# Down product of the experts in split one-pass products, and their weight split on three engines

## The edit

The down weights are split too, and `hid` is split in a high part (a copy by ScalarE) and a low part (a subtraction by GpSimd); the down product becomes three one-pass products, three pairs after the up products. The high parts of weights and of the input are now copies by ScalarE. The weights are split in three chunks of columns (2, 4 and 11 pairs): the high parts by ScalarE, the low parts by VectorE for two chunks and by GpSimd for the third. In `setup`, tiles that only the setup uses are placed so that their space is free afterwards (not shown).

```diff
@@ -973,7 +971,7 @@
 def experts(nc, k):
 
     NB, G = k.NB, k.NB // 2
-    LAG = 2
+    LAG, SLOTS = 3, 5
     ctx = ExitStack()
     with ctx:
         sem = lambda n: k.ctx.enter_context(nc.semaphore("b_" + n))
@@ -982,13 +980,13 @@
         hT = [sb(f"hT{s}", [P, GROUP]) for s in range(2)]
 
         hparts = [[sb(f"h{n}{s}", [P, GROUP], F32R) for n in ("high", "low")] for s in range(2)]
-        spill = sb("spill", [P, GROUP])
-        wparts = [[sb(f"w{m}{n}", [P, (PAIRS + 1) * P], F32R) for n in ("high", "low")] for m in "gu"]
-        wscaled, wspill = sb("wscaled", [P, P]), sb("wspill", [P, P])
+        wparts = [[sb(f"w{m}{n}", [P, (PAIRS + 1) * P], F32R) for n in ("high", "low")] for m in "gud"]
         cT = [sb(f"cT{s}", [3 * NEXP, GROUP], BF16) for s in range(2)]
         act_g = sb("act_g", [P, 2, GROUP])
         gu = sb("gu", [P, 2, GROUP])
-        hid = sb("hid", [P, LAG + 1, GROUP])
+        hid = sb("hid", [P, 2, GROUP])
+        hidp = [sb(f"hid{n}", [P, SLOTS, GROUP], F32R) for n in ("high", "low")]
+        slot_of = lambda s, p: (NP * s + p) % SLOTS
         grp = lambda n: sb(n, [P, TILES, NGROUP])
         full = lambda n: sb(n, [P, TILES, NEXP])
         score, sfc, eq, pre, wts = (full(n) for n in ("score", "sfc", "eq", "pre", "wts"))
@@ -1004,11 +1002,14 @@
         ps_cT = ps_ln[0:3 * NEXP, 0:GROUP // 2].bitcast(BF16)
         ps_col = ps_ln[:, 0:TILES]
         ln = norm_parts(sem, sb, "ln")
-        h_ready, low_done, wsplit_done, logits, sig_done, cparts_ready, cT_ready, cT_done = (
-            sem(n) for n in ("h", "hlow", "wsplit", "logits", "sig", "cparts", "cT", "cTdone"))
-        guc, silu_done, hid_done, down_done, x_done, steps, psteps = (
-            sem(n) for n in ("guc", "silu", "hid", "down", "x", "steps", "psteps"))
+        h_ready, high_done, low_done, whigh_done, wsplit_done, logits, sig_done, cparts_ready, cT_ready, cT_done = (
+            sem(n) for n in ("h", "hhigh", "hlow", "whigh", "wsplit", "logits", "sig", "cparts", "cT", "cTdone"))
+        guc, silu_done, hid_done, hhigh_done, hlow_done, down_done, x_done, steps = (
+            sem(n) for n in ("guc", "silu", "hid", "hidhigh", "hidlow", "down", "x", "steps"))
         NP = PAIRS + 1
+        WCUT = (0, 2, 6, NP)
+        wcols = [slice(a * P, b * P) for a, b in zip(WCUT, WCUT[1:])]
+        chunk = lambda p: sum(p >= c for c in WCUT[1:])
         block = ctx.enter_context(nc.Block())
 
         def bodies(eng, route_all, body, finish):
@@ -1058,8 +1059,8 @@
 
                 pe.wait_ge(hid_done, NP * i + p + 1)
                 w = slice(p * P, (p + 1) * P)
-                if first:
-                    pe.wait_ge(wsplit_done, p + 1)
+                if first and p in WCUT:
+                    pe.wait_ge(wsplit_done, chunk(p) + 1)
                 if p == 0:
                     pe.wait_ge(low_done, i + 1)
                 for ps, (whigh, wlow) in ((ps_g, wparts[0]), (ps_u, wparts[1])):
@@ -1072,41 +1073,55 @@
                     last = nc.tensor.matmul(ps_c[(p + s) % 2][:], k.sele[:, w], cT[s][:], start=True, stop=True)
                 last.then_inc(guc, 1)
 
-            def down(i, p):
-                pe.wait_ge(hid_done, NP * i + p + 3)
+            def down(i, s, p):
+                pe.wait_ge(hhigh_done, NP * i + p + 1)
+                pe.wait_ge(hlow_done, NP * i + p + 3)
                 if p == 0:
                     pe.wait_ge(x_done, i + 1)
-                nc.tensor.matmul(ps_out[:], k.wd[:, p * P:(p + 1) * P], hid[:, p % (LAG + 1), :],
-                                 start=(p == 0), stop=(p == NP - 1)).then_inc(down_done, 1)
+                (whigh, wlow), (high, low) = wparts[2], hidp
+                w, slot = slice(p * P, (p + 1) * P), slot_of(s, p)
+                for j, (wp, hp) in enumerate(((whigh, high), (wlow, high), (whigh, low))):
+                    last = nc.tensor.matmul(ps_out[:], wp[:, w], hp[:, slot, :],
+                                            start=(p == 0 and j == 0), stop=(p == NP - 1 and j == 2))
+                last.then_inc(down_done, 1)
 
             def body(i, s, first=False, last=False):
                 between = {} if last else {0: centre, 2: var, 4: spread, 6: route, 16: turn}
                 for p in range(NP):
                     up(i, s, p, first)
                     if p >= LAG:
-                        down(i, p - LAG)
+                        down(i, s, p - LAG)
                     elif not first:
-                        down(i - 1, NP + p - LAG)
+                        down(i - 1, 1 - s, NP + p - LAG)
                     if p in between:
                         between[p](i + 1, 1 - s)
 
             def finish(i):
                 for p in range(NP - LAG, NP):
-                    down(i, p)
+                    down(i, 1, p)
 
             bodies(pe, route_all, body, finish)
 
         @block.gpsimd
         def _(pool):
-            ch = Chain(pool, psteps)
-            for p in range(NP):
-                w = slice(p * P, (p + 1) * P)
-                for (high, low), whole in zip(wparts, (k.wg, k.wu)):
-                    ch.link(nc.gpsimd.tensor_scalar(wscaled[:], whole[:, w], SPLIT, None, ALU.mult))
-                    ch.link(nc.gpsimd.tensor_tensor(wspill[:], wscaled[:], whole[:, w], ALU.subtract))
-                    ch.link(nc.gpsimd.tensor_tensor(high[:, w], wscaled[:], wspill[:], ALU.subtract))
-                    last = nc.gpsimd.tensor_tensor(low[:, w], whole[:, w], high[:, w].bitcast(F32), ALU.subtract)
-                last.then_inc(wsplit_done, 1)
+            pool.wait_ge(whigh_done, 3)
+            w = wcols[2]
+            for (high, low), whole in zip(wparts, (k.wg, k.wu, k.wd)):
+                last = nc.gpsimd.tensor_tensor(low[:, w], whole[:, w], high[:, w].bitcast(F32), ALU.subtract)
+            last.then_inc(wsplit_done, 1)
+
+            def low_part(i, s, p):
+
+                pool.wait_ge(hhigh_done, NP * i + p + 1)
+                slot = slot_of(s, p)
+                nc.gpsimd.tensor_tensor(hidp[1][:, slot, :], hid[:, (p + s) % 2, :], hidp[0][:, slot, :].bitcast(F32),
+                                        ALU.subtract).then_inc(hlow_done, 1)
+
+            pool.sem_inc(hlow_done, 2)
+            with pool.Fori(0, G // 2) as i:
+                for s in range(2):
+                    for p in range(NP):
+                        low_part(2 * i + s, s, p)
 
         @block.scalar
         def _(act):
@@ -1129,20 +1144,40 @@
                 act.wait_ge(cT_ready, i + 1)
                 nc.scalar.copy(cT[s][:], ps_cT).then_inc(cT_done, 1)
 
+            def high_h(i, s):
+                act.wait_ge(h_ready, i + 1)
+                nc.scalar.copy(hparts[s][0][:], hT[s][:]).then_inc(high_done, 1)
+
+            def high_hidden(i, s, p):
+
+                act.wait_ge(hid_done, NP * i + p + 3)
+                act.wait_ge(down_done, NP * i + p + 1)
+                nc.scalar.copy(hidp[0][:, slot_of(s, p), :], hid[:, (p + s) % 2, :]).then_inc(hhigh_done, 1)
+
             def route_all(i, s):
-                for f in (scale_square, deviation, shift, score_all, turn):
+                for w in wcols:
+                    for (high, low), whole in zip(wparts, (k.wg, k.wu, k.wd)):
+                        last = nc.scalar.copy(high[:, w], whole[:, w])
+                    last.then_inc(whigh_done, 1)
+                    if w is wcols[1]:
+                        scale_square(i, s)
+                for f in (deviation, shift, high_h, score_all, turn):
                     f(i, s)
 
             def body(i, s, first=False, last=False):
-                between = {} if last else {1: scale_square, 2: deviation, 5: shift, 7: score_all, 16: turn}
+                between = {} if last else {1: scale_square, 2: deviation, 5: shift, 6: high_h, 7: score_all, 16: turn}
                 for p in range(NP):
                     act.wait_ge(guc, NP * i + p + 1)
                     act.wait_ge(hid_done, NP * i + p + 1)
                     nc.scalar.activation(act_g[:, (p + s) % 2, :], ps_g[(p + s) % 2][:], ACT.Silu).then_inc(silu_done, 1)
+                    if p > 0:
+                        high_hidden(i, s, p - 1)
+                    elif not first:
+                        high_hidden(i - 1, 1 - s, NP - 1)
                     if p in between:
                         between[p](i + 1, 1 - s)
 
-            bodies(act, route_all, body, lambda i: None)
+            bodies(act, route_all, body, lambda i: high_hidden(i, 1, NP - 1))
 
         @block.vector
         def _(dve):
@@ -1156,10 +1191,8 @@
                 norm_divide_dve(nc, dve, ln, i + 1, ps_ln[:])
 
             def split(i, s):
-                dve.wait_ge(h_ready, i + 1)
+                dve.wait_ge(high_done, i + 1)
                 (high, low), x = hparts[s], hT[s][:]
-                link(nc.vector.scalar_tensor_tensor(spill[:], x, SPLIT, x, ALU.mult, ALU.subtract))
```

(29 more changed lines are left out.)

## The computation

```python
logits = xf.astype(jnp.float32) @ gate_weight.astype(jnp.float32).T
scores = jax.nn.sigmoid(logits)
...
tw = tw / (tw.sum(-1, keepdims=True) + 1e-20)
tw = (tw * SCALE).astype(xf.dtype)
combine = jnp.zeros((T, E), xf.dtype).at[jnp.arange(T)[:, None], topk_idx].add(tw)

def expert_step(acc, inp):
    gu, dn, c = inp
    g = xf @ gu[:I].T
    u = xf @ gu[I:].T
    o = jax.nn.silu(g) * u @ dn.T
    return (acc + c[:, None] * o, None)
routed, _ = jax.lax.scan(expert_step, jnp.zeros_like(xf), (experts_gate_up, experts_down, combine.T))
sh = jax.nn.silu(xf @ shared_gate_w.T) * (xf @ shared_up_w.T)
shared_out = sh @ shared_down_w.T
return (routed + shared_out).reshape(b, s, h)
```

## Baseline

| What | Value |
|---|---|
| Time, median of 3 runs | 2469.12 us (2469.06 to 2469.53) |
| Profiled execution, time and span | 2470.5 us, 2468.5 us |
| Busy share of the span: PE, PEld, DVE, ACT, POOL | 82%, 53%, 70%, 43%, 15% |
| First and last silu of the experts (L1141), 272 of them | 785.1 us, 1546.6 us |
| Silu of a pair (ACT, 128x512, L1141) | 597 ns |
| Product by u, product by c (DVE, 128x512, L1216, L1222) | 688 ns, 687 ns |
| GpSimd TENSOR_TENSOR of 128x512 f32 (L1564, a later stage) | 1041 ns |
| Busy share from 1300 to 1400 us: PE, DVE, ACT, POOL; granted clock | 96.7%, 69.8%, 38.0%, 0%; 1.00 |

### One profiled run, no edit

How to read it: one execution, slowest core, us unless ns; L and a number is a source line. 1 busy time by engine, 2 the same in 40 slices (tenths; PEclk the granted TensorE clock), 3 DMA queues, 4 the chain that set the end, 5 groups by cost and what they waited for, 6 DMA issues and landing times. The chain is left out here.

```text
span 2468.5 us, 42305 instructions
## 1 busy us (share of the span) xinstructions
PE 2019.9 (82%) x13635; PEld 1302.3 (53%) x13635; DVE 1723.3 (70%) x3642; ACT 1054.0 (43%) x2055; POOL 366.4 (15%) x385
## 2 busy tenths in 40 slices
PE   4766788887886899999999999889989988476665
PEld 2433555555554465665566565566666666244333
DVE  5654666666664676677667666587888887488987
ACT  2433444444443333433443332365555555244442
POOL 0320000000006400000000000122122112144443
PEclk9997999999997999999999999899999999678887
DMA  6662222222210000000000000000000000011110
GB/s 203 177 182 78 65 63 60 60 60 64 63 44 1 0 1 1 0 0 0 0 0 0 0 0 0 1 0 0 0 0 0 0 0 1 25 39 42 38 38 21
DMA packets 113072, 81.97 MB, mean 33 GB/s; under 512 B 14248, under 2 KB 105632, under 8 KB 112384
## 3 DMA queue, kind: packets, MB, share of 16 engines
q1 hardware_dynamic: 109144, 75.09, 10.3%
q10 hardware_dynamic: 3880, 6.28, 0.7%
HBM read 49.83 MB, written 27.30 MB: 31 GB/s over the span
## 5 line engine op out<-in xcount | busy, mean ns | idle before, releaser
L1141 ACT ACTIVATE b_act_g<-b_g 128x512 f32<-128x512 f32 x272 | 162.4, 597 | 445.5 <-PE b_c L1072 408.8
L1216 DVE TENSOR_TENSOR b_gu<-b_act_g,b_u 128x512 f32<-128x512 f32 x256 | 176.0, 688 | 220.8 <-ACT b_act_g L1141 209.3
L901 DVE TENSOR_REDUCE a_negmax<-a_s 128x4 f32<-128x1024 f32 (+1 forms) x192 | 234.6, 1222 | 92.6 <-PE a_s L719 92.6
L863 ACT ACTIVATE a_prob<-a_t 128x512 f32<-128x512 f32 x384 | 208.4, 595 | 194.0 <-PE a_t L745 194.0
L1079 PE MATMUL b_out<-b_hid,wd 128*128 128x512 f32 x544 | 279.1, 594 | 8.9 <-DVE xT L1228 8.9
L1564 POOL TENSOR_TENSOR c_adtu<-upto,c_adt 128x512 f32<-128x512 f32 x64 | 64.7, 1041 | 971.5 <-DVE c_adt L1643 971.5
L1068 PE MATMUL b_g<-b_hlow,b_wghigh 128*128 128x512 f32 x272 | 184.0, 676 | 10.8 <-POOL b_wulow L1108 9.9
L1222 DVE TENSOR_TENSOR b_hid<-b_gu,b_c 128x512 f32<-128x512 f32 x256 | 175.8, 687 | 10.9
L739 PE MATMUL a_t<-a_mT,selm 64*128 64x256 bf16 (+1 forms) x1024 | 100.5, 246 | 44.5 <-ACT a_prob L863 44.5
L1399 PE MATMUL c_p<-wconv,c_hpad 128*128 128x256 f32 x512 | 122.2, 388 | 0.0
L1079 PEld LDWEIGHTS b_out<-b_hid,wd 128*128 128x128 f32 x544 | 105.5, 196 | 21.4 <-DVE b_hid L1222 11.1
(11 more groups left out here) (331 smaller groups left out, 4488.9 us busy)
## 6 DMA issues: line engine op xcount, KB each, us to landing
parts_q<-a_partq SPq DMA_DIRECT2D x128, 128.0 KB, 2.3
a_qst<-parts_q SPq DMA_DIRECT2D x128, 128.0 KB
a_kst<-parts_k SPq DMA_DIRECT2D x256, 48.0 KB
parts_k<-a_partk SPq DMA_DIRECT2D x48, 128.0 KB, 2.3
a_kst<-parts_k SPq DMA_DIRECT2D x128, 32.0 KB
d_xg<-xT SPq DMA_DIRECT2D x16, 256.0 KB, 2.3
d_mod<-modrows SPq DMA_DIRECT2D x16, 256.0 KB, 3.2
out<-xT SPq DMA_DIRECT2D x16, 256.0 KB, 2.0
```

Of the source, the lines that this page charges most:

```text
L863: nc.scalar.activation(out, src, ACT.Exp, scale=float(HD) ** -0.5).then_inc(exp_done, 1)
L901: nc.vector.tensor_reduce(out, src, X, ALU.max, negate=True).then_inc(max_done, 1)
L1141: nc.scalar.activation(act_g[:, (p + s) % 2, :], ps_g[(p + s) % 2][:], ACT.Silu).then_inc(silu_done, 1)
L1216: link(nc.vector.tensor_tensor(gu[:, (p + s) % 2, :], act_g[:, (p + s) % 2, :], ps_u[(p + s) % 2][:], ALU.mult))
```

## Timing with the edit

The edit cost 2.0% of the run time.

The changed kernel takes 2518.34 us (median of 4 runs, 2517.17 to 2522.96) against 2469.09 us (median of 4 runs of the kernel before): a ratio of 1.0203, with a 95% interval of 1.0185 to 1.0220. It is 49 us slower; 2441 us were forecast, within 2422 to 2458.

A forecast was written before the change was run, and what follows sets the result against it. TensorE was taken to bound nine of seventeen pairs, VectorE's choice of experts the rest. Savings of 26 + 4 - 5 + 4 = 29 us, less a few for semaphore waits, gave 2441 us, 8 times in 10 between 2422 and 2458.

The forecast's parts named there:

- What a down product costs: TensorE in each of 272 pairs: float32 down product 0.87 us, three one-pass products 0.69, so 0.18 us less per pair.
- Only part of the pairs gains: Experts' stage: VectorE's choice fills pairs from 8 on, so nine of seventeen gain, 1.6 us in each of 16 bodies, 26 us.
- 4 for the last body and for VectorE's two fewer steps: Experts' stage: about 4 us gained, as the last body chooses nothing and two split steps leave VectorE.
- ScalarE's copy of `hid`, at 5 us: ScalarE, idle 1.9 us in most pairs: a 0.6 us copy delays a silu near the sigmoid's table loads, 5 us lost.
- GpSimd's subtraction, 1.04 us at that size, fits in a pair and lies three pairs ahead of its reader: GpSimd in every pair: the 1.04 us subtraction fits and comes early enough for its reader; no cost in the sum.
- strongest rival: GpSimd's subtraction slows VectorE's products 0.5 us in nine pairs of 15 bodies, 68 us lost, 2508 us; slower given 0.08.
- The clock: TensorE in the experts' stage, 785 to 1547 us: granted clock read as 1.00, no term for a change in it.
- The opening, at a gain of 4 us: Start: TensorE's 8.2 us wait for GpSimd's weight split goes, ScalarE's 4 us of weight copies precede the first norm; 4 gained.

## Review

### Why the prediction was wrong

**The main cause.** GpSimd's subtraction of the low part of `hid`, new in every pair, ran at the same time as two short steps at the end of VectorE's choice of experts; these steps did not end until the subtraction had ended. They took 1.22 and 1.38 us instead of 0.29, the wait of TensorE's matmuls for the choice's result grew from about 0.9 to 3.5 us (of its weight load from 1.77 to 3.95), and in that wait TensorE's granted clock fell from 1.00 to 0.50 in each of the 15 bodies that choose for the next one. With the subtraction left out, the kernel took 2447.5 us instead of 2518.3; with all the work kept and only two subtractions of a body held back behind the choice, 2456.2 us, below the 2469 us of before. So these two collisions, with the clock that they cost, are 62 us, more than the whole loss of 49.

**What a down product costs: right.** The float32 product was put at 0.87 us and three one-pass products at 0.69, 0.18 us less for a pair. The trace after has pairs of 2.29 us where there were 2.48.

**Only part of the pairs gains: right in size.** It was forecast that the choice on VectorE bounds nearly half of the pairs, so that a body gains 1.6 us. With neither the copy nor the subtraction in the kernel, a body took 45.84 us against 47.59, 1.75 us less, and the kernel 2435.0 us, 35 us below before (forecast: 26 us for the pairs, 4 for the last body and for VectorE's two fewer steps, 4 for the opening).

**ScalarE's copy of `hid`, at 5 us: too small.** Putting the copy back, still without the subtraction, cost 12.5 us (2435.0 to 2447.5 us). The place was foreseen, near the sigmoid's table loads, but not the size. Once in each body the copy stands ahead of the sigmoid, at the head of the choice, and a body got 0.57 us longer (45.84 to 46.41 us), about the copy's own 0.61 us. That this one place makes the price is argued from where it stands, not tried.

**"GpSimd's subtraction, 1.04 us at that size, fits in a pair and lies three pairs ahead of its reader": the step that failed.** The subtraction took 1.29 us and not 1.04, but it does fit in a pair of 2.29, and its reader waits 1.4 us for it in the whole stage. It was judged by who reads its result and not by who works beside it, and so it stood in the sum at nothing; it cost 71 us, the clock included (2518.3 against 2447.5 without it). The prediction did name GpSimd slowing VectorE as its strongest rival, at 2508 us, and set it aside because VectorE's product took 687 ns while GpSimd split weights. That the rival's time lies near the measured 2518 is luck: it had the products 0.5 us longer, and they stayed at 687 and 688 ns, nor did it have the clock. The row on the products was true and spoke of the wrong steps. The products read one operand from PSUM. The steps that were held up read both operands from SBUF, and there the trace of before had the sign already, in the part of the stage where GpSimd split weights:

```profile
776.73 0.46 POOL L1107 TENSOR_TENSOR b_wuhigh<-b_wscaled,b_wspill 128x128 fp32r<-128x128 f32 x1
776.83 0.50 DVE L1182 SCALAR_TENSOR_TENSOR b_eq<-b_pre,b_eq 128x128 f32<-128x128 f32 x1
...
780.60 0.45 POOL L1106 TENSOR_TENSOR b_wspill<-b_wscaled,wu 128x128 f32<-128x128 f32 x1
780.72 0.48 DVE L1211 TENSOR_TENSOR b_cparts<-b_crest,b_cparts 128x128 bf16<-128x128 f32 x1
```

Both steps take 0.29 us in later bodies, when GpSimd is idle. The low part of the input took 0.83 and 0.84 us in the first two groups and 0.69 in the others. In the kernel after, four kinds of steps stand at 1.38 (the last part of the choice's result), 1.24 (the weights of the choice), 1.06 (the low part of the input) and 0.65 us (the head of the choice) in the median, where they took 0.29, 0.29, 0.69 and 0.28. GpSimd's operations were only short (0.45 to 0.53 us in the median) and early before, so they cost little.

The Trainium skill states this on its page "SBUF — State Buffer", under "Who interferes with whom": a VectorE instruction with two SBUF inputs contends with a GpSimd instruction that reads SBUF, the order of issue decides which of the two is blocked, and a VectorE instruction with at most one SBUF input does not contend outside VectorE's 2-port modes. The trace agrees for the steps that began second: those of 128x128 elements end 0.15 us after the subtraction, the one of 128x512 elements 0.55 us after it, and the products with one PSUM operand do not stretch. A step with one input is not always safe: beside GpSimd's weight split a cast of VectorE from float32 to bf16 took 0.43 us instead of 0.22. And GpSimd can be the one that waits: where a VectorE step with two SBUF operands had begun 0.46 us ahead of it, its step of 0.53 us took 0.87.

**The clock: not in the sum at all.** The trace before shows a granted clock of 1.00 in all the stage behind its opening, and the prediction took it as given. Read ahead of its matmuls, TensorE waited 3.5 us for the choice in the change, and the clock fell at all 15 waits; with the subtraction left out it waited 1.5 us, and the clock fell at 1 of 15. With 12 products whose results nobody uses put into that wait, all else as in the change, the wait was 0.8 us, the clock never fell there and the kernel took 2484.0 us, 34 us less. The Trainium skill, on its page "TensorE: Matmul & The Clock Gate" under "HAM oscillation — how this bites in real kernels", tells of a kernel that loses its clock in a wait in every turn of a loop; this is such a case, with the wait made by another engine's chain instead of by a transfer.

**The opening, at a gain of 4 us: right in direction, nearer 7.** TensorE's waits for the weights' split are gone, but ScalarE's copies of the weights put the first norm 3.5 us later, and one of GpSimd's long subtractions of weights held one step of the first choice for 3.05 us, where it took 0.46 before. From the first product of the stage to the third turn of the choice's result it is 126.4 us before, which after two bodies of 47.59 leaves 31.2 us. In the change it is 126.5 us, which after two bodies of 50.95 leaves 24.6, and with neither copy nor subtraction in the pairs 116.0 us, which after two bodies of 45.84 leaves 24.3. So the opening gained about 7 us in both.

**The account.** From 2470.1 us, the kernel before as measured beside these runs: the shorter pair and the opening -35.1, the copy +12.5, the held steps +36.5 (2447.5 to 2484.0, with TensorE kept busy), the clock +34.3 (to 2518.3). The two terms at the end are 70.8 us together; 62.2 of them came back when only two subtractions of a body were held back. The terms hold in this order of taking; another order may share them out otherwise.

### What to carry to other kernels

Before work is given to an idle GpSimd, ask which instructions of VectorE with both operands in SBUF will run beside it, and whether they lie in a chain that somebody waits for. Each can be held until GpSimd's instruction has ended, so a short step pays for a long neighbour: here 0.29 us became 1.38. Look for the sign in the trace before, in those steps and not in others. If the work is needed later, a wait that lets GpSimd start only behind such a chain can give the time back, as it did here. And where a change makes TensorE faster than the chain that it waits for, look at the granted clock behind the wait: the clock lost there can cost about as much as the longer wait itself, 34 us here beside 36.

### What was not expected of the hardware

- A step of 0.29 us became 1.38 us when it began 0.03 us after a GpSimd subtraction of 1.26 us; another on 128x128 elements, 0.6 us earlier, kept its 0.29 us.
- Waits of TensorE's matmuls of 3.5 us lost the granted clock at all 15 places. Waits of 1.5 us lost it at 1, 2 and 3 of 15, in the kernels without the subtraction, without copy and subtraction, and with two subtractions held back. Waits of 0.8 us (with the added products) and of about 0.9 us (before) lost it at none. After a fall the products came every 0.43 us instead of 0.23, for some 5 us.
- The half clock and the held steps cost about the same, 34 and 36 us, but a list of mean durations hardly shows the first: the products for u took 0.40 us in the mean after, and 0.39 with TensorE kept busy. The two held steps stand in it with 1.31 and 1.19 us instead of 0.29.
